# Halved spreads of B, small rows first, zero products at the start and a new order in a Mamba and expert kernel

## What was changed

A spread of B writes 128 columns instead of 256, in the second half of its part of the bank, and `drive` reads them for both channel halves and writes all 256 back. The small rows `ln_g`, `ln_b` are asked for on the queue of SyncE right behind the first block of x, and `A_log` on ScalarE's. The rows of b1 get a tile of their own (`b1_rows`), are turned later (`TURN_B1`), and the early turn of `late_rows` no longer waits for them. The warm-up products read zeros, start before the identity is made, and stand in eight places instead of four. VectorE runs the first convolution before it normalizes blocks 1 to 3, and ScalarE the first silu and a table load before it copies their transposes. `ACT_BIAS` has one zero left instead of six: there the bias of a unit comes from a product on TensorE, with a one ScalarE adds it in four activations. `POOL_ADDS` has 14 ones instead of 12. All step tables are new.

```diff
-WARM = [4, 3, 0, 2]
+WARM = [5, 0, 2, 11, 0, 1, 3, 1]
...
 PREPARE = {'pe_conv0': 0,
- 'pe_conv1': 1,
- 'pe_gate0': 2,
- 'act_silu': 0,
- 'pe_gate1': 9,
+ 'pe_conv1': 0,
+ 'pe_gate0': 6,
+ 'act_silu': 2,
+ 'pe_gate1': 8,
  'pe_xdbl': 9,
- 'dve_xdbl': 15,
- 'pe_dt': 15,
- 'act_soft': 9}
-LEAD = {0: 4, 1: 3, 2: 3, 3: 1}
-DECAY = {1: 17, 2: 60, 3: 87}
-STEP_INPUT = {1: 19, 2: 44, 3: 32}
-POOL_ADDS = {0: [0, 0, 0, 0, 0, 0, 0, 0],
- 1: [1, 0, 1, 0, 1, 1, 1, 0],
- 2: [0, 1, 0, 1, 1, 0, 1, 0],
+ 'dve_xdbl': 17,
+ 'pe_dt': 17,
+ 'act_soft': 13}
+LEAD = {0: 4, 1: 3, 2: 2, 3: 1}
+DECAY = {1: 20, 2: 59, 3: 91}
+TURN_B1 = {'pe': 36, 'act': 41}
+STEP_INPUT = {1: 25, 2: 35, 3: 25}
+POOL_ADDS = {0: [0, 0, 0, 1, 1, 0, 0, 0],
+ 1: [1, 1, 1, 1, 0, 0, 1, 1],
+ 2: [1, 1, 0, 0, 1, 0, 0, 0],
  3: [1, 1, 0, 0, 1, 0, 0, 0]}
-ACT_BIAS = {0: [0, 0, 1, 0, 1, 0, 1, 1],
- 1: [0, 1, 1, 0, 1, 1, 1, 1],
+ACT_BIAS = {0: [1, 0, 1, 1, 1, 1, 1, 1],
+ 1: [1, 1, 1, 1, 1, 1, 1, 1],
  2: [1, 1, 1, 1, 1, 1, 1, 1],
  3: [1, 1, 1, 1, 1, 1, 1, 1]}
...
-LAYER1 = {0: [9, 12, 18, 20, 25, 30, 33, 33],
- 1: [10, 10, 14, 19, 24, 25, 31, 38],
- 2: [9, 12, 14, 19, 28, 31, 37, 38],
- 3: [7, 9, 10, 13, 14, 28, 36, 46]}
-HIDDEN = {0: [17, 18, 19, 25, 29, 34, 38, 44],
- 1: [12, 12, 19, 20, 27, 32, 36, 39],
- 2: [13, 17, 19, 25, 29, 33, 38, 41],
- 3: [10, 12, 16, 26, 29, 37, 50, 71]}
-LAYER2 = {0: [17, 27, 31, 32, 37, 39, 40, 45],
- 1: [17, 23, 24, 27, 35, 38, 40, 43],
- 2: [18, 19, 26, 31, 35, 37, 39, 44],
- 3: [25, 30, 30, 31, 35, 46, 49, 64]}
-EXPERT = {0: [22, 29, 30, 34, 38, 39, 41, 49],
- 1: [21, 24, 29, 30, 39, 41, 42, 48],
- 2: [21, 24, 28, 31, 36, 39, 50, 52],
- 3: [33, 39, 42, 50, 53, 54, 57, 65]}
-OUTPUT = {0: 58, 1: 62, 2: 79, 3: 71}
+LAYER1 = {0: [9, 13, 14, 20, 22, 31, 33, 36],
+ 1: [11, 12, 14, 19, 22, 24, 35, 41],
+ 2: [11, 13, 15, 17, 27, 30, 36, 37],
+ 3: [9, 10, 10, 11, 24, 31, 36, 49]}
+HIDDEN = {0: [12, 17, 17, 23, 32, 33, 40, 43],
+ 1: [11, 13, 17, 22, 33, 36, 37, 39],
+ 2: [15, 16, 22, 28, 29, 34, 37, 38],
+ 3: [12, 19, 26, 31, 38, 39, 46, 63]}
+LAYER2 = {0: [18, 22, 31, 32, 34, 37, 40, 45],
+ 1: [18, 21, 22, 24, 36, 40, 41, 47],
+ 2: [16, 17, 29, 33, 35, 36, 39, 43],
+ 3: [11, 36, 44, 44, 46, 52, 55, 66]}
+EXPERT = {0: [23, 29, 33, 34, 38, 40, 45, 49],
+ 1: [18, 23, 27, 37, 39, 41, 44, 47],
+ 2: [19, 23, 31, 34, 35, 39, 40, 52],
+ 3: [21, 33, 34, 39, 45, 47, 48, 49]}
+OUTPUT = {0: 63, 1: 59, 2: 74, 3: 68}
...
         GC, BC, CBC, NEARLY = 0, 1, 2, 2 + NH
-        DTB, DSC, B1C, NLATE = 0, NH, 2 * NH, 2 * NH + UN
-        rows, late_rows = sb("rows", [NEARLY, P]), sb("late_rows", [NLATE, P])
-        cols, late_cols = sb("cols", [P, NEARLY]), sb("late_cols", [P, NLATE])
+        DTB, DSC, NLATE = 0, NH, 2 * NH
+        rows, late_rows, b1_rows = sb("rows", [NEARLY, P]), sb("late_rows", [NLATE, P]), sb("b1_rows", [UN, P])
...
             sp.dma_start(xs[:, 0, :], x[0:P, :]).then_inc(x_loaded[0], 16)
+            sp.dma_start(rows[GC:GC + 1, :], ln_g.rearrange("(h p) -> h p", p=P)).then_inc(rows_loaded, 16)
+            sp.dma_start(rows[BC:BC + 1, :], ln_b.rearrange("(h p) -> h p", p=P)).then_inc(rows_loaded, 16)
             sp.dma_start(rows[CBC:CBC + NH, :], conv_b.rearrange("(h p) -> h p", p=P)).then_inc(rows_loaded, 16)
             sp.dma_start(xs[:, 1:NCH, :], x[P:T, :].rearrange("(i p) d -> p i d", p=P)).then_inc(x_loaded[1], 16)
-            sp.dma_start(Amat[:, :, :], A_log.rearrange("(h p) n -> p h n", p=P)).then_inc(alog_loaded, 16)
-            sp.dma_start(wxp_raw[:, :, :], W_xp.rearrange("(h p) n -> p h n", p=P)).then_inc(wxp_loaded, 16)
             sp.dma_start(late_rows[DTB:DTB + NH, :], dt_bias.rearrange("(h p) -> h p", p=P)).then_inc(late_loaded, 16)
             sp.dma_start(late_rows[DSC:DSC + NH, :], D_skip.rearrange("(h p) -> h p", p=P)).then_inc(late_loaded, 16)
+            sp.dma_start(wxp_raw[:, :, :], W_xp.rearrange("(h p) n -> p h n", p=P)).then_inc(wxp_loaded, 16)
+            sp.dma_start(wdt[:, :], W_dt).then_inc(wdt_loaded, 16)
             sp.dma_start(conv_raw[:, :], conv_w.rearrange("c a k -> (c a k)").partition_broadcast(P)).then_inc(conv_loaded, 16)
-            sp.dma_start(wdt[:, :], W_dt).then_inc(wdt_loaded, 16)
             sp.dma_start(wz[:, :], W_in[:, DI:2 * DI]).then_inc(wz_loaded, 16)
-            sp.dma_start(late_rows[B1C:B1C + UN, :], b1.rearrange("e (f p) -> (e f) p", p=P)).then_inc(late_loaded, 16)
+            sp.dma_start(b1_rows[:, :], b1.rearrange("e (f p) -> (e f) p", p=P)).then_inc(b1_rows_loaded, 16)
             sp.wait_ge(b1_zeroed, 1)
             sp.dma_start(b1_raw[0:FC, :, :], b1.rearrange("e (f p) -> f e p", p=P)).then_inc(b1_loaded, 16)
...
                                base=-(LOW_ROW + RANK), pattern=[[-1, NST]], channel_multiplier=1).then_inc(consts, 1)
+            pool.memset(b1_raw[:, :, :], 0.0).then_inc(b1_zeroed, 1)
...
 
-            pool.memset(b1_raw[:, :, :], 0.0).then_inc(b1_zeroed, 1)
             skip_weights()
...
             act.dma_start(win[:, :], W_in[:, 0:DI]).then_inc(win_loaded, 16)
-            act.dma_start(rows[GC:GC + 1, :], ln_g.rearrange("(h p) -> h p", p=P)).then_inc(rows_loaded, 16)
-            act.dma_start(rows[BC:BC + 1, :], ln_b.rearrange("(h p) -> h p", p=P)).then_inc(rows_loaded, 16)
+            act.preload_act_table_set(EXP_LN_TABLES)
             act.dma_start(taps[:, :, :], conv_w.rearrange("(h p) a k -> p h (a k)", p=P)).then_inc(taps_loaded, 16)
-            act.preload_act_table_set(EXP_LN_TABLES)
+            act.dma_start(Amat[:, :, :], A_log.rearrange("(h p) n -> p h n", p=P)).then_inc(alog_loaded, 16)
 
             def inverse_deviation(dst, var, ready, base, scale=1.0, eps=EPS):
...
             def first_step_size():
-                act.preload_act_table_set(SOFTPLUS_TABLES)
                 act.wait_ge(first_dt, 1)
...
                         last = act.activation(hb[:, i % HID, f, :], hidden_bank(c, e)[:, f * P:(f + 1) * P], ACT.Relu,
-                                              bias=late_cols[:, B1C + u:B1C + u + 1])
+                                              bias=b1_cols[:, u:u + 1])
                     last.then_inc(relu_done, 1)
+
+            def copy_b1():
+                act.wait_ge(b1_turned, 1)
+                act.activation(b1_cols[:, :], opsum[:, 0:UN], ACT.Copy).then_inc(b1_copied, 1)
+                act.wait_ge(b1_copied, 1)
 
...
                         step_sizes()
+                if STEPS * c + s == TURN_B1["act"]:
+                    copy_b1()
...
             act.preload_act_table_set(SILU_TABLES)
+            silu_first()
+            act.preload_act_table_set(SOFTPLUS_TABLES)
             turn(1)
-            silu_first()
             first_step_size()
...
         def _(pe):
-            pe.wait_ge(consts, 1)
+            pe.wait_ge(idle_zeroed, 1)
 
             def warm_up(bank, times):
                 for _ in range(times):
-                    pe.matmul(bank[:, 0:P], ident[:, :], ident[:, :], start=True, stop=True)
+                    pe.matmul(bank[:, 0:P], idle[:, 0:P], idle[:, 0:P], start=True, stop=True)
 
             def keep_busy(at):
                 for k in range(KEEP.get(at, 0)):
                     if at < PREPARE["pe_xdbl"] or PREPARE["pe_dt"] <= at < STEPS + BEHIND[0]["pe_turn_y"]:
-                        if k == 0 and at > PREPARE["pe_dt"]:
+                        if k == 0 and at >= PREPARE["pe_dt"]:
                             pe.wait_ge(xd_ready, 2)
-                        pe.matmul(work[:, :], ident[:, :], idle[:, :], start=True, stop=True)
+                        pe.matmul(work[:, :], idle[:, 0:P], idle[:, :], start=True, stop=True)
                     elif STEPS + BEHIND[0]["pe_turn_y"] <= at < STEPS + min(LAYER1[0]):
                         if k == 0:
                             pe.wait_ge(delta_ready, NH)
-                        pe.matmul(hpsum[1][:, :], ident[:, :], idle[:, :], start=True, stop=True)
+                        pe.matmul(hpsum[1][:, :], idle[:, 0:P], idle[:, :], start=True, stop=True)
...
                     n = 2 * p + s
-                    last = pe.matmul(vb[i % VB][:, s, :, :], pick[:, n:n + 1].broadcast_to([XR, P]),
-                                     xd[:, span(c)].unsqueeze(1).broadcast_to([XR, NH, P]), start=True, stop=True)
+                    last = pe.matmul(vb[i % VB][:, s, NH - 1, :], pick[:, n:n + 1].broadcast_to([XR, P]), xd[:, span(c)],
+                                     start=True, stop=True)
                 last.then_inc(b_filled, 1)
...
 
+            def turn_b1():
+                pe.wait_ge(b1_rows_loaded, 16)
+                pe.wait_ge(delta_ready, NH)
+                pe.transpose(opsum[:, 0:UN], b1_rows[:, :], ident[0:UN, 0:UN]).then_inc(b1_turned, 1)
+
...
                 bank, before = expert_bank(c, e), last_in_expert_bank(c, e)
+                if c == 0 and e == 0:
+                    pe.wait_ge(b1_copied, 1)
                 if c == 0 and e % (E // 2) == 0:
...
+            pe.wait_ge(consts, 1)
```

(170 more changed lines are left out.)

## The program it belongs to

```python
x = L0_attn_x                                   # (8, 512, 128), one batch per core
x = x + _layernorm(_L0_attn_ref(_layernorm(x, axis=-1), ...), axis=-1)
x = x + _layernorm(_L0_ffn_ref(_layernorm(x, axis=-1), ...), axis=-1)
...
    # attn: xn = layernorm(x, ln_g, ln_b)
    xz = xn @ W_in
    xi, z = jnp.split(xz, 2, axis=-1)           # 256 channels each
    xc = silu(conv(xi, conv_w) + conv_b)        # depthwise, 4 taps
    x_dbl = xc @ W_xp
    dt_lo, Bm, Cm = jnp.split(x_dbl, [DT_RANK, DT_RANK + D_STATE], axis=-1)   # 8, 16, 16
    delta = jax.nn.softplus(dt_lo @ W_dt + dt_bias)
    A = -jnp.exp(A_log)
    def step(h, inp):
        dt_t, B_t, C_t, u_t = inp
        dA = jnp.exp(dt_t[..., None] * A)
        h = h * dA + (dt_t * u_t)[..., None] * B_t[:, None, :]
        y = jnp.einsum('bdn,bn->bd', h, C_t)
        return (h, y)
    ...
    y = (y + xc * D_skip) * jax.nn.silu(z)
    return y @ W_out + x
...
    # ffn: every expert, weighted by the softmax over the two best
    h = jax.nn.relu(flat_x @ W1[e] + b1[e])
    y = h @ W2[e] + b2[e]
    final_output = final_output + y * w[:, None]
```

## Where the time went without the edit

| quantity | value |
|---|---|
| median of 3 runs | 143.69 us (142.07 to 156.48) |
| profiled execution: device time | 142.48 us |
| profiled execution: spans of the cores | 136.3 to 140.0 us |
| mean granted TensorE clock of the cores | 0.988 to 0.999 |
| TensorE products busy | 122.4 us (88%) |
| VectorE, ScalarE, GpSimd busy | 92.8, 97.5, 80.8 us |

### Its profile

How to read it: one execution, slowest core, us unless ns; L and a number is a source line. 1 busy time by engine, 2 the same in 40 slices (tenths; PEclk the granted TensorE clock), 3 DMA queues, 4 the chain that set the end, 5 groups by cost and what they waited for, 6 DMA issues and landing times.

```text
span 138.9 us, 2692 instructions; the slowest of 8 cores (136.3 to 140.0 us)
## 1 busy us (share of the span) xinstructions
PE 122.4 (88%) x846; PEld 105.0 (76%) x846; DVE 92.8 (67%) x239; ACT 97.5 (70%) x319; POOL 80.8 (58%) x129
## 2 busy tenths in 40 slices
PE   5519999988599989999988999998999989999980
PEld 5307856745265468889987989988989978999980
DVE  2571482997498869677759898987999735242333
ACT  2647699699997375499647778937979635855641
POOL 4139992970899568994622998893599800430000
PEclk9999999999999999999999999999999999999999
DMA  3640047827998820000630000000000000000000
GB/s 82 147 99 0 12 98 245 239 86 197 270 353 275 310 100 5 0 0 0 178 129 0 2 2 0 24 0 0 0 5 0 0 19 0 7 2 0 9 10 19
DMA packets 6469, 10.16 MB, mean 73 GB/s; under 512 B 1536, under 2 KB 3256, under 8 KB 6456
## 3 DMA queue, kind: packets, MB, share of 16 engines
q1 hardware_dynamic: 6036, 9.86, 24.0%
q10 hardware_dynamic: 420, 0.14, 0.4%
HBM read 9.70 MB, written 0.29 MB: 72 GB/s over the span
## 4 chain that ended last, share of the span: by engine, by line
PE 67%; ACT 12%; DVE 7%; issue 5%; DMA 4%; SPq 3%; POOL 2%; DVEq 0%; POOLq 0%
PE hpsum L974 16%; PE opsum L988 15%; PE ypsum L901 6%; PE hpsum L819 4%; PE vb L877 4%; DMA late_rows<-in_L_ffn_b 4%; ACT aring L673 3%; PE ypsum L988 3%; PE vb L974 3%; PE work L789 2%; PE hpsum L961 2%; PE vb L782 2%; PE work L926 1%; PE work L943 1%; PE work L924 1%
## 5 line engine op out<-in xcount | busy, mean ns | idle before, releaser
L568 POOL TENSOR_TENSOR pring<-hst,cb 128x512 f32<-128x512 f32 x32 | 40.6, 1274 | 7.9 <-DVE hst L1138 5.0
L1138 DVE TENSOR_TENSOR_SCAN hst<-aring,vb 128x512 f32<-128x512 f32 x32 | 38.8, 1212 | 3.1 <-ACT aring L673 3.0
L673 ACT ACTIVATE aring<-delta,Amat 128x127 f32<-128x127 f32 x128 | 40.7, 395 | 0.0
L988 PE MATMUL opsum<-w,hb 128*128 128x128 f32 x224 | 30.0, 277 | 0.0
L974 PE MATMUL hpsum<-xft,w 128*128 128x128 f32 x224 | 29.8, 280 | 0.0
L974 PEld LDWEIGHTS hpsum<-xft,w 128*128 128x128 f32 x224 | 26.8, 192 | 1.8 <-issue 1.5
L725 ACT ACTIVATE hb<-hpsum,late_cols 128x128 f32<-128x128 f32 x88 | 24.9, 371 | 4.6 <-PE hpsum L974 4.5
L988 PEld LDWEIGHTS opsum<-w,hb 128*128 128x128 f32 x224 | 27.2, 192 | 0.2
L1125 DVE TENSOR_TENSOR vb<-du,vb 128x512 f32<-128x512 f32 x32 | 21.8, 684 | 3.8 <-PE vb L877 3.8
L877 PE MATMUL vb<-xd,pick 88*128 88x256 f32 x64 | 16.0, 339 | 1.2 <-DVE hst L1138 1.2
L901 PE MATMUL ypsum<-ident,pring 128*128 128x128 f32 x104 | 15.9, 274 | 0.8 <-POOL pring L568 0.8
(11 more groups left out here) (148 smaller groups left out, 169.6 us busy)
## 6 DMA issues: line engine op xcount, KB each, us to landing
cb<-c_dram SPq DMA_DIRECT2D x8, 512.0 KB, 6.0
w<-in_L_ffn_W SPq DMA_DIRECT2D x2, 1024.0 KB, 9.4
conv_raw<-in_L_attn_conv_w SPq DMA_DIRECT2D x1, 512.0 KB, 5.8
out_x<-xo SPq DMA_DIRECT2D x4, 64.0 KB, 1.6
xs<-in_L_attn_x SPq DMA_DIRECT2D x1, 192.0 KB, 3.6
win<-in_L_attn_W_in ACTq DMA_DIRECT2D x1, 128.0 KB, 2.8
wz<-in_L_attn_W_in SPq DMA_DIRECT2D x1, 128.0 KB, 5.5
wout<-in_L_attn_W_out SPq DMA_DIRECT2D x1, 128.0 KB
```

The lines of the kernel that those rows point to most:

```text
L568: pool.tensor_tensor(pring[:, i % RP, :, :, :], hst[:, 2 * p:2 * p + 2, :, :], cb[:, c % CBUF, 2 * p:2 * p + 2, :].unsqueeze(2).broadcast_ ...
L673: act.activation(aring[:, i % RA, s, h, 1:P], delta[:, h, c * P + 1:(c + 1) * P], ACT.Exp, scale=Amat[:, h, n:n + 1]).then_inc(exp_done, 1)
L988: last = pe.matmul(bank[:, 0:D], hb[:, (E * c + e) % HID, f, :], w2[:, e, f, :], start=(f == 0), stop=(f == FC - 1))
L1138: dve.tensor_tensor_scan(hst[:, 2 * p:2 * p + 2, :, :].rearrange("p s h t -> p (s h t)"), aring[:, i % RA, :, :, :].rearrange("p s h t -> ...
```

## Timing with the edit

The kernel now needs 6.7% more time.

The changed kernel took 152.52 us (median of 4 runs, 152.0 to 152.67), the kernel before 143.15 us (median of 4, 142.07 to 156.48): a ratio of 1.067, 95% interval 1.0514 to 1.0825. It is slower. This number can't be understood without the clock that the chip granted TensorE, which was not the same in the runs compared: three of the four runs of before lie at 142.07 to 143.69 us and one at 156.48, and all runs of after above 152.

A forecast was written before the change was run, and what follows sets the result against it. The prediction took first-chunk preparation up to about 25 us and TensorE's nearly gapless chain from 46 us as the bounds: 143.0 - 3.5 - 3.5 = 136.0 us, range 132.0 to 141.5.

The forecast's parts named there:

- the granted clock reads full: Remark on the early part of the kernel: TensorE is slow there although its granted clock shows the full value.
- zero products from the start: Before 25 us: multiplying zeros early should bring TensorE's fast rate sooner, worth 1 to 2 us on the convolution.
- the 0.06 for slower: Whole kernel: the chance given to a slower time, beside 0.80 for faster by over 2% and 0.14 for within 2%.
- strongest way to a slower time: Over 64 spreads, 128-column products cost as much as or twice 256-column ones, taking back 7 us or more: 145 us.
- The sum of 136.0 us: Whole kernel: 143.0 us less 3.5 us before the experts and 3.5 us in the later TensorE-bound stretch.
- The head: Up to about 25 us, preparing the first chunk: earlier x_dbl and an earlier fast rate, taken as 3.5 us saved.
- The first product of x_dbl: First chunk: without the wait for b1 it starts near 10.3 us instead of 12.26, 2 us earlier.
- The 7.21 us: Time of the 16 convolution products before the change, from which an earlier fast rate should save 1 to 2 us.
- The steady part: From 46 us to the end, bound by TensorE: some 5 us of savings, of which 3.5 us were kept.
- the halved spreads: After 46 us: half the columns save 0.11 us in each of about 22 pairs, 2.4 us.
- the five bias products: After 46 us: removed from TensorE, 0.43 us each and 0.2 us more in products behind them, 2 to 3 us.
- the two additions: After 46 us: two more additions on GpSimd save 0.4 us.

## Review

### Why the prediction was wrong: the work was counted, the granted clock was not

**The main cause.** The measured 152.52 us against 143.15 us compares runs at different granted clocks of TensorE. In every execution of the changed kernel in that measurement at least one pair of cores ran at a mean clock of 0.82 to 0.84 and took 149 to 151 us (in the profiled one cores 4 and 5, granted 0.81 from about 18.5 us on); cores at the high clock took 131.6 to 134.7 us. Three of the four runs of the kernel before took 142.07 to 143.69 us, and one 156.48; its profiled execution (142.48 us) had all cores near 1.0. The kernel's time is that of its slowest core, so one low pair (two neighbouring cores at the lowered clock; no pair was ever split) makes it. With both kernels on one chip side by side the changed kernel took 152.14 us and the kernel before 158.38 us, and the one execution of the changed kernel with no low pair took 135.34 us. At either clock the changed kernel is faster: its median core by 4.6% at the high clock (132.3 against 138.7 us) and by 3.5% at the low one (149.6 against 155.0 us). The low clock costs a core 17 us (149.6 against 132.3), more than twice what the change saves.

**What starts the low clock.** The folded convolution of chunks 1 to 3: 16 products of 384 columns with real data. With its weights made zero and not one instruction less, no pair of 16 was low and the time was 135.76 us; the unedited changed kernel on the same chip had 16 low pairs of 32. The fall came at 18.4 and 18.6 us, before any product that reads what the convolution wrote. The zero products ahead of it (the warm-up) and behind it (the keep-busy products) are not alike: without any zero products 0 pairs of 24 were low and the time was 141.07 us, without the warm-up alone 3 of 20, median 136.23 us (135.66 to 152.95), without the keep-busy products alone 8 of 16, at 153.89 us. The likely way, argued and only in part shown, is that the warm-up puts more of the convolution at the full rate. For it: no core whose convolution took 7.2 us or more fell in any profiled execution, and in one without the warm-up the cores with 6.66 to 7.03 us fell to 0.81 and those with 7.54 to 8.20 us did not. Against it as the whole account: with 11 of the warm-up calls taken out a core with 5.68 us stayed high and one with 6.95 us fell, and six cores of the changed kernel's profile and three of the kernel before stayed high with 5.33 us.

The Trainium skill, in "TensorE: Matmul & The Clock Gate", section "Seeing it yourself", tells of a peak-current limiter that takes a die to 13/16 of the clock once three of its cores run dense matmuls, holds it while the load lasts, and isn't tripped by all-zero operands. The 0.81, its staying until the end, and the missing fall with zeros agree. The page has it take the whole die; here it took pairs of cores (4 and 5 alone in one execution, 6 and 7 alone in another), so the measurement decides.

**The step that failed.** The prediction read "the granted clock reads full" from one profile and added up work at that clock. It wanted the fast rate early ("zero products from the start should bring the fast rate earlier, worth 1 to 2 us") and asked nothing of what a faster TensorE on all eight cores would trigger. The run of 156.48 us in the times of before was the sign that such a second level existed, and neither the range of 132.0 to 141.5 us nor the 0.06 for slower gave it a place. In the sum the clock was a term put at nothing; it measured 17 us on a core of a low pair. The prediction's strongest way to a slower time, halved spreads that cost more than whole ones, had nothing to do with it: a pair of them took 0.17 us, a pair of whole ones 0.23 us.

**Point by point, at the high clock.**
- The sum of 136.0 us, 7 us less than 143.0, was right there: 135.34 us for the execution with no low pair, 135.66 to 136.23 us for the three without the warm-up and without low pairs.
- The head, 3.5 us: by the slowest core at the high clock the first expert product starts at 47.6 to 48.7 us in place of 51.4, 2.7 to 3.8 us earlier; by the median core it is 2.8 us (47.4 in place of 50.2). The way differed. The first product of x_dbl (the projection that gives the first chunk's step sizes, B and C) was to come 2 us earlier; it came at 10.7 to 12.1 us on the eight cores in place of 11.1 to 12.7, 0.8 us earlier in the median. The 22 instructions of the early zero products hold it: they end at 10.2 to 11.7 us, and TensorE works without a gap from there to x_dbl. The folded convolution took 5.33 us on every core that kept the high clock. The 7.21 us that the prediction set out from was the slowest of eight cores; it gains 1.9 us, as forecast, but three others had 5.33 us before the change too, and the median core (6.0 us) gains 0.6.
- The steady part, 3.5 us: measured 3.2 us (80.4 in place of 83.6) from the first product of the experts' first layer to the last of their second layer that writes the tile `opsum`.
- Within it, the halved spreads were sized wrong: a pair went from 0.23 to 0.17 us, 0.06 and not 0.11. With the spreads of 256 columns put back the kernel took 152.77 us against 152.14 and 152.52 in other sessions, 0.2 to 0.6 us more, not 2.4, and its cores at the high clock took 132.3 us in the median, those of the changed kernel 132.3 and 132.9.
- What is left of the 3.2 us then falls to the five bias products, the two additions and the new order; no run took these apart. That the steady total came out near 3.5 us is in part luck, since one of its terms was far too large.

**What stays open.** Whether the change made the low clock more common than the kernel before has it. On one chip 11 early calls of zero products went with it clearly (33 of 36 pairs low with them, 24 of 44 without, each in two kernels); on another chip the changed kernel and the kernel before were alike, 16 of 32 and 21 of 44. Of 24 later runs of the kernel before none was free of a low pair, while three of its first four runs had the short time; no run here says why that occasion was kinder to it.

### What to carry to other kernels

Ask of every change that fills TensorE or speeds it up, on all cores at once, what the granted clock will do; look at the list of cores before any row, and compare the cores of one level with one another. A spread of times such as 142 to 156 us in a baseline is a second level, and a range or a chance has to hold it. Zero products that keep the rate up are worth having behind a short dense stretch of real data (5 us here), and those in front of it can cost far more: the median was 136.23 us without them and 152.14 us with them, though two of the five runs without them still took over 151 us.

### What the runs showed of the hardware that was not expected

- The granted clock falls by pairs of cores. In 45 executions of the changed kernel and the edited ones and 24 of the kernel before, no pair was split. In the profiled executions the two cores of a pair fell within about half a microsecond of each other.
- It depends on the numbers multiplied, not only on the instructions: 0 low pairs of 16 with zeros in one stage of 5.33 us, 16 of 32 with real data.
- Once fallen to 0.81 it never came back to 1.00 in the 130 us that were left. Core 5 of the changed kernel went to 0.50 from about 30 to 34 us and then back to 0.81; without the keep-busy products a low core was at 0.50 from 31 to 58 us, and then at 0.81 again.
- Early on the records of the granted clock read 1.00 while the products went at half the rate: 0.21 us for an instruction of 128 columns in the kernel before at 11 us, 0.11 us in its experts. In the changed kernel the same 0.21 us stands at 5 us and 0.11 us at 11 us.
- At the full rate a pair of rounded-float products of 128 columns holds TensorE for 0.17 us, a pair of 256 columns for 0.23 us: half the columns save a quarter.
